# A two-layer vision tower: biases as a contraction row, the variances in one operation, an unsplit convolution, and a new order

### What does this kernel compute?

```python
h = tok(x)                                   # 16x16 patch convolution + bias + position rows: (16, 36, 192)
h = LN(h + attn0(h))                         # 12 heads, weights 1 + A + A*A/2, then @ w_proj + b_proj
h = LN(h + ffn0(h))                          # ffn0: ln1, softmax attention (out_w, out_b), dense GELU layer,
                                             #       ln2, gate, 4 experts of which 2 are weighed in
h = LN(h + attn1(h))                         # one head over 192 channels; its value bias bv
h = LN(h + ffn1(h))                          # two norms by half of the batch, 12-head attention (b_proj), GELU layer;
                                             # second half: sum of 3 branches of width 192, 96, 64,
                                             #              each weighed by gumbel_weights[i]
# LN(x) = (x - mean) / sqrt(var + 1e-5); ln1, ln2, n1, n2 have a gain and a shift besides
# out = (hidden @ w2 + b2) * gumbel_weights[i], and o = (heads @ w_proj + b_proj)
```

### What does the change do?

The second block's convolution becomes pieces `("d", t)`, one a tile, in plain float32, written into R instead of G; its casts go, and its patches are loaded tile by tile ahead of the first qkv weights. The position rows have a piece `cp` of their own, and the first two tiles of a block are added to them before the third is there. The biases of the four output projections are loaded as row 96 of the projection weights, against a row of ones in the tile that holds KT and OT (`with_ones`); GpSimd's residual sums for them go. Two variances, `var + EPS` and `(1 + EPS) * var + EPS**2`, become one addition of two constants, the second divided by `1 + EPS`, for which three gains are scaled once. The channels of a scaled input are written whole by ScalarE, and VectorE makes both parts from them. The branch weights are applied in the second sum instead of on the hidden layer. The four orders and IDLE are new (66 dummy products before, 59 after).

```diff
-BROWS = ["conv_b", "A0_bp", "A1_bp", "mlp_b2", "A2_bv", "A3_bp", "fc2_b"]
+BROWS = ["conv_b", "mlp_b2", "fc2_b"]
...
+ORDER = [('c', 0), ('d', 0), ('x', 0, 0), ('d', 1), ('d', 2), ('x', 0, 1), ('k', 0, 0), ('q', 0, 0), ('k', 0, 1), ('S', 0, 0, 0), ('vt', 0, 0), ('q', 0, 1),
...
+    ('h', 'M', 1, 0), ('h', 'M', 1, 1), ('h', 'M', 1, 2), ('s', 'M', 0), ('s', 'M', 1), ('x', 3, 0), ('x', 3, 1), ('gate', 0), ('h', 'E0', 0, 0),
...
+VECTOR_ORDER = [('cp', 0), ('c', 0), ('cp', 1), ('x', 0, 0), ('qs', 0), ('ql',), ('c', 1), ('x', 0, 1), ('k', 0, 0), ('k', 0, 1), ('ws', 0, 0, 0),
...
+IDLE = {('x', 0, 1): 2, ('v', 0, 1, 1): 2, ('T', 0, 1, 1): 2, ('x', 1, 0): 1, ('W', 0, 1, 1): 2, ('T', 0, 1, 3): 1, ('O', 0, 1): 1,
+    ('T', 1, 0, 1): 2, ('T', 1, 1, 3): 1, ('O', 1, 1): 3, ('gate', 0): 1, ('x', 3, 1): 14, ('gate', 1): 2, ('x', 4, 0): 2, ('s2', 0): 1,
+    ('z2', 0): 1, ('x', 4, 1): 1, ('s2', 1): 2, ('z2', 1): 3, ('T', 3, 1, 2): 5, ('T', 3, 1, 3): 5, ('s', 'F', 0): 2, ('h', 'V1', 1, 0): 1,
+    ('h', 'V1', 1, 1): 1, ('s', 'V1', 1): 1}
...
-            for t in range(BTILES):
-                load(f"x{t}", xp_sb[:, 0, t, :, :], x[:, 0, t, :, :])
+            for t in range(TILES):
+                load(f"x{t}", xp_sb[:, t // BTILES, t % BTILES, :, :], x[:, t // BTILES, t % BTILES, :, :])
             load("qkv0", qkv_sb[0][:], qkv0)
-            load(f"x{BTILES}", xp_sb[:, 1, :, :, :], x[:, 1, :, :, :])
             load("pos1", pos_sb[:, bt(1), :], pos[:, bt(1), :])
             load("brows", brows_sb[:], brows.partition_broadcast(128))
-            load("proj0", proj_sb[0][:], proj0)
+            load("pbias", proj_all[HALF:HALF + 1, :, 0, :], pbias)
+            load("proj0", proj_sb[0][0:HALF, :, :], proj0)
             load("qkv1", qkv_sb[1][:], inw)
...
-                        if b == 0:
-                            last = mm(g[:, t, :], xp_sb[:, b, t, k, :], conv_sb[:, k, :],
-                                      start=(k == 0), stop=(k == PATCH_K - 1))
-                        else:
-                            last = mm_split(g[:, t, :], [p[:, t, k, :] for p in patch_parts],
-                                            [p[:, k, :] for p in conv_parts], k == 0, k == PATCH_K - 1)
+                        last = mm(g[:, t, :], xp_sb[:, 0, t, k, :], conv_sb[:, k, :], start=(k == 0), stop=(k == PATCH_K - 1))
+                    if t == BTILES - 2:
+                        last.then_inc(first_patches, 1)
                 last.then_inc(full, 1)
+
+            def second_block_patches(t):
+                if t == 0:
+                    pe.wait_ge(loaded["conv_w1"], 16)
+                pe.wait_ge(loaded[f"x{BTILES + t}"], 16)
+                at = 2 * BANK + SLOT * t
+                for k in range(PATCH_K):
+                    last = mm(R_slots[0:TILE, at:at + DIM], xp_sb[:, 1, t, k, :], conv_sb[:, k, :],
+                              start=(k == 0), stop=(k == PATCH_K - 1))
+                if t > 0:
+                    last.then_inc(second_patches, 1)
...
-                        last = mm(g[:, t, :], OT[:, k, at:at + TILE], w[:, k, 0:DIM], start=(k == 0), stop=(k == 1))
+                        n = HALF + 1 - k
+                        last = mm(g[:, t, :], with_ones[0:n, k, at:at + TILE], w[0:n, k, 0:DIM], start=(k == 0), stop=(k == 1))
...
-                if k in GAINS and (k, b) not in BOTH_X:
+                    act.wait_ge(gains_scaled, 3)
+                if k in GAINS:
+                    gain, shift = GAINS[k][b]
                     for a in range(2):
-                        gain, shift = GAINS[k][b]
-                        A(whole[:, a, :], g[:, a, :], ACT.Identity, bias=gcol(shift, a), scale=gcol(gain, a)).then_inc(act_step, 1)
-                        act_steps[0] += 1
-                    act.wait_ge(act_step, act_steps[0])
+                        A(whole[:, a, :], g[:, a, :], ACT.Identity, bias=gcol(shift, a), scale=gcol(gain, a)).then_inc(xs_whole, 1)
+                    return
                 for a, rows in ((0, slice(0, 128)), (1, slice(REST, 128))):
-                    if (k, b) in BOTH_X:
-                        gain, shift = GAINS[k][b]
-                        if a == 1:
-                            act.wait_ge(xs_sum, 2 * BOTH_X.index((k, b)) + 1)
-                        A(upper[rows, a, :], g[rows, a, :], ACT.Identity, bias=gcol(shift, a)[rows, :],
-                          scale=gcol(gain, a)[rows, :]).then_inc(xs_hi, 1)
-                    else:
-                        src = whole if k in GAINS else g
-                        A(upper[rows, a, :], src[rows, a, :], ACT.Copy).then_inc(xs_hi, 1)
+                    A(upper[rows, a, :], g[rows, a, :], ACT.Copy).then_inc(xs_hi, 1)
 
...
-                var = mv[:, at, 1]
-                if NORMS[norm] == 2:
-                    link(v.tensor_scalar(shifted_var[:, 1, at], var, 1.0 + EPS, EPS * EPS, ALU.mult, ALU.add))
-                v.tensor_scalar(shifted_var[:, 0, at], var, EPS, None, ALU.add).then_inc(
-                    pair_stats if len(ts) == 2 else third_stats, 1)
+                n = NORMS[norm]
+                v.tensor_tensor(shifted_var[:, 0:n, at], mv[:, at, 1].unsqueeze(1).broadcast_to([TILE, n, len(ts)]),
+                                epsilons[:, 0:n, 0:len(ts)], ALU.add).then_inc(pair_stats if len(ts) == 2 else third_stats, 1)
...
+            def position_rows(b):
 
                 dve.wait_ge(loaded[f"pos{b}"], 16)
                 if b == 0:
                     dve.wait_ge(loaded["conv_b"], 16)
                 link(v.tensor_tensor(pos_sb[:, bt(b), :], pos_sb[:, bt(b), :],
                                      conv_b[:].unsqueeze(1).broadcast_to([TILE, BTILES, DIM]), ALU.add))
-                wait_full(dve, ("c", b))
-                out_of(("c", b), v.tensor_tensor(H[:, bt(b), :], gslots(("c", b), TILE, BTILES), pos_sb[:, bt(b), :], ALU.add))
+
+            def patch_rows(b):
+
+                first, last = b * BTILES, (b + 1) * BTILES - 1
+                if b == 0:
+                    g = gslots(("c", 0), TILE, BTILES)
+                    dve.wait_ge(first_patches, 1)
+                else:
+                    g = R_slots[0:TILE, 2 * BANK:].rearrange("p (s c) -> p s c", c=SLOT)[:, 0:BTILES, 0:DIM]
+                    dve.wait_ge(second_patches, 1)
+                v.tensor_tensor(H[:, first:last, :], g[:, 0:BTILES - 1, :], pos_sb[:, first:last, :], ALU.add).then_inc(dve_step, 1)
+                steps[0] += 1
+                if b == 0:
+                    wait_full(dve, ("c", 0))
+                else:
+                    dve.wait_ge(second_patches, 2)
+                ins = v.tensor_tensor(H[:, last, :], g[:, BTILES - 1, :], pos_sb[:, last, :], ALU.add)
+                if b == 0:
+                    out_of(("c", 0), ins)
+                else:
+                    ins.then_inc(second_patches_read, 1)
+                    dve.wait_ge(second_patches_read, 1)
+                    v.memset(R[32:64, 3, :], 1.0).then_inc(pad_set, 1)
 
             def lower_part(k, b):
 
-                i = SPLIT_X.index((k, b))
                 turn = ("x", k, b)
                 whole, upper, lower = XT[:, :, bc(b)], XH[:, :, bc(b)], XL[:, bc(b)]
                 g = gbanks(turn, 128, BLOCK)
-                if (k, b) in BOTH_X:
-                    wait_full(dve, turn)
-                    if (k, b) == (1, 0):
-                        dve.wait_ge(loaded["gcols"], 16)
-                    gain, shift = GAINS[k][b]
-                    for a in (1, 0):
-                        if a == 0:
-                            dve.wait_ge(xs_hi, 2 * i + 1)
-                        v.tensor_scalar(whole[:, a, :], g[:, a, :], gcol(gain, a), gcol(shift, a), ALU.mult,
-                                        ALU.add).then_inc(xs_sum, 1)
-                    wait_emptied(dve, turn)
-                src = g if k not in GAINS else whole
-                dve.wait_ge(xs_hi, 2 * i + (1 if k not in GAINS else 2))
-                v.tensor_tensor(lower, src[:, 0, :], upper[:, 0, :].bitcast(F32), ALU.subtract).then_inc(xs_lo, 1)
-                if k not in GAINS:
-                    dve.wait_ge(xs_hi, 2 * i + 2)
-                v.tensor_tensor(upper[0:REST, 1, :], src[REST:128, 1, :], upper[REST:128, 1, :].bitcast(F32),
-                                ALU.subtract).then_inc(xs_lo, 1)
+                for a, rows in ((0, slice(0, 128)), (1, slice(REST, 128))):
+                    if k in GAINS:
+                        dve.wait_ge(xs_whole, 2 * SCALED_X.index((k, b)) + a + 1)
+                        link(v.tensor_copy(upper[rows, a, :], whole[rows, a, :]))
+                    else:
+                        dve.wait_ge(xs_hi, 2 * PLAIN_X.index((k, b)) + a + 1)
+                    src = whole if k in GAINS else g
+                    v.tensor_tensor(lower if a == 0 else upper[0:REST, 1, :], src[rows, a, :], upper[rows, a, :].bitcast(F32),
+                                    ALU.subtract).then_inc(xs_lo, 1)
...
```

(172 more changed lines are left out.)

84 lines of the change are left out of this document (33 added, 51 removed), and 96 rows, old and new, of tables (IDLE, ORDER, POOL_ORDER, SCALAR_ORDER).

### What does the profiler show before the change?

How to read it: one execution, slowest core, us unless ns; L and a number is a source line. 1 busy time by engine, 2 the same in 40 slices (tenths; PEclk the granted TensorE clock), 3 DMA queues, 4 the chain that set the end, 5 groups by cost and what they waited for, 6 DMA issues and landing times.

```text
span 303.1 us, 6662 instructions
## 1 busy us (share of the span) xinstructions
PE 284.0 (94%) x2668; PEld 255.6 (84%) x2668; DVE 209.9 (69%) x474; ACT 167.8 (55%) x332; POOL 65.5 (22%) x69
## 2 busy tenths in 40 slices
PE   8799999989999999999999999989998999999991
PEld 5797987868788889999999999788887878898991
DVE  2594568788867495893624836748897998476985
ACT  1367874347877367374857550841476548716420
POOL 0365802150230210400000000304116045010401
PEclk9999999988999999999999999999999999999997
DMA  6990003000301103114030402202000000000001
GB/s 208 363 333 1 2 3 107 0 0 2 117 34 45 63 1 94 66 16 168 2 104 12 137 37 80 58 4 58 2 0 2 0 2 1 2 2 0 2 26 32
DMA packets 6926, 16.59 MB, mean 55 GB/s; under 512 B 1165, under 2 KB 3889, under 8 KB 6897
## 3 DMA queue, kind: packets, MB, share of 16 engines
q1 hardware_dynamic: 5840, 15.05, 15.3%
q10 hardware_dynamic: 1056, 1.13, 1.4%
HBM read 15.29 MB, written 0.88 MB: 53 GB/s over the span
## 4 chain that ended last, share of the span: by engine, by line
PE 75%; DVE 13%; issue 5%; ACT 5%; POOL 1%; POOLq 0%; DVEq 0%; ACTq 0%
PE R L555 7%; PE R L556 6%; PE R L557 6%; PE G L562 5%; PE G L566 4%; PE G L564 4%; PE G L563 4%; PE G L565 4%; PE R L714 4%; PE R L680 4%; PE G L650 4%; PE G L630 3%; PE G L662 2%; PE G L544 2%; PE R L695 2%
## 5 line engine op out<-in xcount | busy, mean ns | idle before, releaser
L1015 ACT ACTIVATE hid_tmp<-G,hcols_sb 128x288 f32<-128x288 f32 x84 | 37.1, 494 | 33.6 <-PE G L566 25.1
L555 PE MATMUL R<-w_parts,hid_hi 128*96 128x192 f32 x216 | 54.7, 253 | 0.1
L556 PE MATMUL R<-w_parts,hid_hi 128*96 128x192 f32 x216 | 54.4, 252 | 0.0
L557 PE MATMUL R<-w_parts,hid_lo 128*96 128x192 f32 x216 | 54.3, 252 | 0.0
L1525 POOL TENSOR_TENSOR rs<-shifted_var,mhalf 96x2 f32<-96x2 f32 (+2 forms) x24 | 17.6, 733 | 149.0 <-DVE shifted_var L1143 148.9
L1296 DVE TENSOR_TENSOR hid_lo<-hid_tmp,hid_hi 128x576 fp32r<-128x576 f32 x33 | 25.1, 771 | 16.8 <-ACT hid_hi L1027 16.8
L555 PEld LDWEIGHTS R<-w_parts,hid_hi 128*96 128x96 f32 x216 | 34.8, 161 | 0.7 <-issue 0.7
L557 PEld LDWEIGHTS R<-w_parts,hid_lo 128*96 128x96 f32 x216 | 34.9, 162 | 0.0
L556 PEld LDWEIGHTS R<-w_parts,hid_hi 128*96 128x96 f32 x216 | 34.9, 162 | 0.0
L1027 ACT ACTIVATE hid_hi<-hid_tmp 128x576 fp32r<-128x576 f32 x33 | 22.6, 685 | 3.1 <-PE R L557 2.1
L1302 DVE TENSOR_TENSOR w_parts<-raw_w,w_parts 128x768 fp32r<-128x768 f32 (+1 forms) x24 | 19.8, 851 | 5.9 <-ACT w_parts L1044 5.8
(11 more groups left out here) (181 smaller groups left out, 716.7 us busy)
## 6 DMA issues: line engine op xcount, KB each, us to landing
raw_w<-in_ew SPq DMA_DIRECT2D x4, 768.0 KB, 4.3
raw_w<-in_ew SPq DMA_DIRECT2D x4, 576.0 KB, 4.6
keys<-in_x SPq DMA_DIRECT2D x3, 288.0 KB, 5.2
keys<-in_x SPq DMA_DIRECT2D x1, 864.0 KB, 10.5
raw_w<-in_mw SPq DMA_DIRECT2D x1, 768.0 KB, 14.8
raw_w<-in_fw SPq DMA_DIRECT2D x1, 768.0 KB, 4.7
brows_sb<-in_brows SPq DMA_DIRECT2D x1, 675.5 KB, 12.3
values<-in_conv_w ACTq DMA_DIRECT2D x2, 288.0 KB, 4.6
```

The lines of the kernel that those rows point to most:

```text
L555: mm(o, w[0], m[0], start=start, stop=False)
L556: mm(o, w[0], m[1], start=False, stop=False)
L557: return mm(o, w[1], m[0], start=False, stop=stop)
L1015: out_of(turn, A(tmp[:, u, :], gbanks(turn, 128, BLOCK)[:, u, :], ACT.Gelu, bias=hcols_sb[:, bias, 2 * i + u:2 * i + u + 1]))
```

### What were the times without the change?

| | |
|---|---|
| median of 3 runs | 305.27 us (304.51 to 305.72) |
| profiled execution: its own time, its span | 304.99 us, 303.1 us |
| TensorE busy | 284.0 us (94%), 2668 matmuls |
| VectorE busy | 209.9 us (69%), 474 instructions |
| ScalarE busy | 167.8 us (55%), 332 |
| GpSimd busy | 65.5 us (22%), 69 |
| chain that ended last | TensorE 75%, VectorE 13%, issue 5%, ScalarE 5%, GpSimd 1% |
| granted clock, mean | 0.987 |

### What did the forecast say?

TensorE, busy for 284.0 of 303.1 us, was taken to set the time. Minus 1.8, 0.9 and 0.4, plus 1.2, minus about 1 turned 305.3 into 302.4 us, range 297.5 to 306.0.

### Did it help?

The edit saved 1.7% of the run time.

| | before | after |
|---|---|---|
| median | 305.3 us (304.51 to 305.72, 4 runs) | 299.84 us (299.64 to 300.25, 4 runs) |
| ratio of the two | 1 | 0.9826 [0.9803, 0.9848] |
| profiled execution: its own time, its span | 304.99 us, 303.1 us | 300.25 us, 298.5 us |
| granted clock, mean | 0.987 | 0.995 |

What follows compares the result with a forecast made beforehand.

Steps and rivals of the forecast that it cites:

- smaller loads of VectorE and GpSimd: In the attention stages, VectorE and GpSimd have less to do: minus about 1 us.
- The start saves 1.8 us: First convolutions: minus 1.9 (wait for H), minus 1.5 (dummies), plus 1.1 (unsplit), plus 0.5 (new dummies), if second patches arrive in time.
- ScalarE writes the scaled inputs: Inputs of scaled projections: 0.3 us less chain at perhaps three exposed places, 0.9 us saved.
- The bias row costs TensorE nothing, and GpSimd hardly stands on the chain: Bias row rides in an existing contraction; residual additions leave GpSimd, hardly on the chain; no separate saving given.
- The order between dense layer and experts costs 1.2 us: Both second sums precede the two transposes, 14 dummies ahead of the second instead of 7: plus 1.2 us.
- One operation for both variances, 0.4 us: Where the chain passes the variances: about 0.2 us four times at most, half exposed, 0.4 us saved.
- The other side: TensorE waits at norms and behind VectorE's key spreading some 5 us more: 307.3 us; chance of slower 0.16.

### Why the prediction had the direction right and the size too small

The forecast was 302.4 us, the kernel took 299.84: 5.4 us saved instead of 2.9. The main cause, as far as the runs show it: new orders and new operations pay only together. The changed operations with a fitting start and otherwise the old orders took 304.70 us beside 304.56 (ratio 0.9999 [0.9985, 1.0014]). The changed kernel with only the way put back in which the scaled inputs are split, all new orders kept, took 304.97 us beside 305.12 (ratio 0.9993 [0.9974, 1.0012]): nothing was left of the gain. Both together take 299.84. The second carrier is the bias rows: with GpSimd's sums put back it took 301.86 us. These two, 5.1 and 2.0 us, are prices inside the new order and don't add up to parts of a sum. The new orders on all the old operations took 316.42 us (ratio 1.0364 [1.0308, 1.0421]), but that kernel kept the old loads and GpSimd's old order as well, so its time is no price of the orders.

The step that failed is the method of the sum: it gave each operation a price of its own, read in the old order, and gave the order a price only where it looked harmful. That the sum still came within 2.6 us is in part luck: its terms missed both ways, one of them, 1 us for smaller loads of VectorE and GpSimd, had no row behind it, and the largest gain stood in no term.

- *The start saves 1.8 us: no wait for H (patches plus position rows), no dummies, an unsplit convolution for a split one.* The mechanism was there: the 1.92 us wait and the 12 dummy passes are gone, and the unsplit product took 6.2 us where the split one took 4.9. The sum was not: with the same share of the products done, the changed kernel is 0.3 us behind at 27 us. Its first convolution took 7.47 us where 6.02 had been seen: from 5.5 to 6.5 us 4 of its passes ended where it was 8 before. But with that slowness shortened by 1.1 us, by setting the warm-up input earlier, the kernel still took 299.93 us. TensorE's gaps were not what set that stage. VectorE waited for the load of the second position rows until 15.29 us and had work up to the second H at 19.46, for which TensorE waited 0.86 us; then ScalarE waited 0.78 us for the load of the dense layer's weights, which its order puts ahead of the first queries. On the half rate: "TensorE: Matmul & The Clock Gate" of the Trainium skill, section "Part 1: The HAM clock gate", has the throttled 1.2 GHz state as the default and the count of slow first products as varying from run to run; 7.47, 6.41 and 6.02 us for the same 36 passes, in three kernels with one profile each, are in line with it.
- *ScalarE writes the scaled inputs, 0.3 us at three places, 0.9 us.* Mechanism right, size wrong: 5.1 us in the new order. The prediction counted shorter instructions (a cast of 0.306 us for a scaling of 0.576). What counts is who has to take turns. In the old way ScalarE's second rounded half waits for VectorE's first whole one, and VectorE is still in a norm of 1.46 us; ahead of the experts TensorE was idle 2.15 us of 116 to 120 and then ran at a clock of 0.61. In the new way it was idle 0.00 us, at 1.00. The 14 dummy products there were the same in both. The wait was paid twice: 2.15 us idle, and then eleven products of 128x288 at 0.24 us apiece where the others take 0.13, 1.2 us.
- *The bias row costs TensorE nothing, and GpSimd hardly stands on the chain.* The first half held: 12 passes took 2.12 to 2.20 us with it and 2.11 to 2.19 without. The second is the wrong inference: GpSimd's share of the chain was 1%, but with its sums back the kernel took 2.0 us more. TensorE waited 0.60 us for a small copy of GpSimd's that stood behind the sums, and 0.91 us for queries that ScalarE made late, as it stood waiting for a load; how much of that the four biases in the broadcast row caused isn't shown. The sums slowed VectorE too: six key spreads took 11.22 us with them and 8.78 without. But TensorE waited for none of these spreads, so no run shows that this cost time. "SBUF — State Buffer" of the Trainium skill, section "Who interferes with whom", has VectorE and GpSimd share a port pair that is locked for a whole instruction, and names a VectorE operation with two inputs in SBUF beside a GpSimd one that reads there; the trace agrees in kind, as the spreads are such operations: 1.04 us by itself, 2.26 to 2.49 us beside a sum or a spread of GpSimd's.
- *The order between dense layer and experts costs 1.2 us.* It cost 1.8, the dummies 3.15 us where they were 1.67. Near enough. But the sum looked at the new order there alone. It missed the 3.9 us of 60.8 to 70.9 us, where TensorE used to be idle for 1.12 us behind the second block's first norm, with its clock at 0.83 and 0.75 after that, and where the new order has transposes to run; and it missed 1.8 us in the second layer's attention (214 to 289 us).
- *One operation for both variances, 0.4 us; smaller loads, 1 us.* Not separated by any run. One row speaks for more than was counted: the second variance took 1.49 us instead of 0.17 once, beside GpSimd's key spread, on the norm's chain in that very stretch. With the new operations but the old order the stretch was 1.6 us shorter, and this was not kept: 1.4 us were lost again by 117 us. But the new order avoids that overlap without the new operation as well: on the old operations its second variance took 0.17 us there.
- *The other side: 5 us of waits at norms and key spreads, 307.3 us.* Waits of this kind came only where the orders met old parts: in the kernel of 316.42 us TensorE waited 2.12 us for a key spread of GpSimd's, whose order was the old one, and lost 5.6 us ahead of the experts.

Open: which moves of the order make the 3.9 us. Moving one norm's two transposes behind three pieces in the kernel before made it slower, 309.43 us, as ScalarE's queue then stood in front of its rounded half. The clock by itself is at best a small part: four more dummies in that place kept it at 1.00 and the time was 305.25 us, ratio 1.000 [0.9976, 1.0024]. Of the 1.8 us at 214 to 289, neither the orders nor the operations alone gave more than 0.7, and how they give it together was not looked into. The variances, the branch weights and the casts that left the start were not tried alone, nor were the new orders with one old operation each but for the two above.

### What carries over to other kernels?

When a change brings new operations and a new static order together, don't price the operations in the old order: ask which hand-overs between two engines the new order makes tight, and which operation takes one of them out. An engine's share of the chain doesn't tell how much its work delays others, so look at the same instruction's shortest and longest time, and then at whether anything waited for the longer one: here the slowed key spreads cost nothing that shows, and a small copy behind GpSimd's sums did. A gain at the start counts only if the loads and the engines that feed the next stages are early enough to follow.

### What did the runs show of the hardware?

- A VectorE instruction on 96x2 numbers took 0.165 to 0.167 us, and 1.487 us once, at 61.30 us, with GpSimd's key spread beside it for 1.46 us. A norm of one tile took 0.37 us in the median and 1.45 to 1.48 us beside a GpSimd sum, before and after the change alike.
- A two-input VectorE operation on 96x864 numbers took 1.04 us by itself and 2.26 to 2.49 us beside a GpSimd operation of the same kind or a GpSimd sum. GpSimd's took longer too: 2.5 us for a key spread that took 1.64 by itself.
- After 1.57 to 3.03 us of idle TensorE within four, its mean granted clock fell from full rate (2.4 GHz) over the next four: to 0.50 with two transposes moved in the kernel before (3.03 us idle), 0.60 with the new orders on the old operations (1.57), 0.61 with the old split of scaled inputs in the changed kernel (2.15). Products of 128x288 then came 0.24 us apart and not 0.13, the lower level of 1.2 GHz for a part of that stretch.
- The first 36 passes of 192 columns took 6.02, 6.41 or 7.47 us, in kernels that differ little ahead of them, while the windows there show a clock of 1.00. The products after them came at the full rate.
